# Rounding of the feed-forward weight tiles: subtraction of the magic number and transpose in one PSUM accumulation, scales spread by a product, one clip-and-scale pass

**Trace summary.** The page is one execution under the profiler, slowest core; times in us unless marked ns, Lnnn a source line. Parts: engine busy times, 40 slices in busy tenths (PEclk is TensorE's granted clock), DMA queues, the critical chain, the costliest instruction groups (busy, mean ns, idle before and its releaser), DMA issues.

```text
span 873.3 us, 12207 instructions
## 1 busy us (share of the span) xinstructions
PE 768.7 (88%) x3816; PEld 586.8 (67%) x3824; DVE 608.5 (70%) x1102; ACT 442.2 (51%) x1083; POOL 330.1 (38%) x298
## 2 busy tenths in 40 slices
PE   2788887766676968999999999999999999999998
PEld 1566666552243556777787777877777877777775
DVE  5999879966888755765666756667656666656655
ACT  2645444442443446556555556655565656545520
POOL 2445456544766545233322333322333223224320
PEclk9799999887988989999999999999999999999999
DMA  8633233126000003310312202103103102000002
GB/s 295 207 121 109 92 114 113 49 87 203 0 1 1 1 28 82 109 37 14 108 25 61 59 24 84 48 12 84 48 12 108 36 0 61 13 1 1 1 1 96
DMA packets 52234, 55.60 MB, mean 64 GB/s; under 512 B 7576, under 2 KB 33304, under 8 KB 52192
## 3 DMA queue, kind: packets, MB, share of 16 engines
q1 hardware_dynamic: 52192, 55.09, 20.2%
HBM read 44.59 MB, written 10.49 MB: 63 GB/s over the span
## 4 chain that ended last, share of the span: by engine, by line
PE 56%; ACT 3%; DVE 2%; POOL 1%; issue 1%; DVEq 0%; ACTq 0%; POOLq 0%
PE c_q L170 6%; PE c_q L168 6%; PE c_q L169 6%; PE c_ot L1495 6%; PE c_o L168 6%; PE c_o L169 6%; PE c_o L170 6%; PE c_s L1482 6%; PE c_pt L1489 3%; ACT pr L1265 1%; POOL wo_lo L1250 1%; DVE nmax L1343 0%; ACT pT L1272 0%; DVE oT_lo L1354 0%; PE c_o L1609 0%
## 5 line engine op out<-in xcount | busy, mean ns | idle before, releaser
L1219 POOL TENSOR_TENSOR pn<-pr,rinv 128x512 f32<-128x512 f32 x64 | 66.6, 1040 | 335.8 <-DVE rinv L1350 335.8
L1265 ACT ACTIVATE pr<-sc_m,nmax 128x128 f32<-128x128 f32 x256 | 99.7, 391 | 111.8 <-DVE nmax L1345 111.8
L168 PE MATMUL c_o<-wo_hi,oT_hi 128*128 128x512 f32 x256 | 107.8, 421 | 3.3 <-DVE oT_lo L1354 3.3
L169 PE MATMUL c_o<-wo_lo,oT_hi 128*128 128x512 f32 x256 | 102.0, 398 | 0.0
L170 PE MATMUL c_o<-wo_hi,oT_lo 128*128 128x512 f32 x256 | 101.7, 397 | 0.0
L168 PE MATMUL c_q<-xT_hi,split 128*128 128x512 f32 x240 | 99.5, 415 | 0.0
L170 PE MATMUL c_q<-xT_hi,split 128*128 128x512 f32 x240 | 94.7, 395 | 0.0
L169 PE MATMUL c_q<-xT_lo,split 128*128 128x512 f32 x240 | 94.1, 392 | 0.0
L1482 PEld LDWEIGHTS c_s<-raw 128*128 128x128 f32 x512 | 67.4, 193 | 31.4 <-issue 31.3
L146 POOL TENSOR_TENSOR r_sin<-r_swap,tab 128x512 f32<-128x512 f32 x64 | 82.3, 1286 | 9.2 <-ACT r_swap L141 8.5
L151 DVE TENSOR_TENSOR r_cos<-c_q,tab 128x512 f32<-128x512 f32 x60 | 41.5, 691 | 62.9 <-ACT r_swap L141 62.9
(11 more groups left out here) (257 smaller groups left out, 1844.9 us busy)
## 6 DMA issues: line engine op xcount, KB each, us to landing
raw<-in_L_xattn_wq_dram SPq DMA_DIRECT2D x32, 256.0 KB, 4.6
wo_raw<-in_L_xattn_wo_dram SPq DMA_DIRECT2D x28, 256.0 KB, 2.7
kt_scratch<-k_rot SPq DMA_DIRECT2D x16, 256.0 KB, 2.1
v_scratch<-v_out SPq DMA_DIRECT2D x16, 256.0 KB, 2.3
raw<-kt_scratch SPq DMA_DIRECT2D x8, 512.0 KB, 3.7
raw<-v_scratch SPq DMA_DIRECT2D x8, 512.0 KB, 5.0
raw<-in_L_ffn_w_down_dram SPq DMA_DIRECT2D x8, 344.0 KB, 3.7
raw<-in_L_ffn_w_gate_dram SPq DMA_DIRECT2D x10, 256.0 KB, 4.2
```

The lines of the kernel that those rows point to most:

```text
L168: pe.matmul(out_ap, lhs[0], rhs[0], start=start, stop=False)
L169: pe.matmul(out_ap, lhs[0], rhs[1], start=False, stop=False)
L1219: pool.tensor_tensor(pn[:, :, :], pr[:, :, :], rinv[:, :].unsqueeze(2).broadcast_to([P, R, S]), ALU.mult).then_inc(s_nrm, 1)
L1265: last = act.activation(pr[:, h, :], sc_m[:, h, :], ACT.Exp, bias=nmax[:, 1, h:h + 1], scale=L1_SCALE, accum_out=rsum[:, h:h + 1])
```

**Timings so far.**

- time, median of 3 runs: 876.67 us (873.44 to 877.1)
- the profiled execution's own time, and its span: 875.12 us, 873.3 us
- PE busy in the span: 768.7 us (88%)
- DVE busy: 608.5 us (70%)
- ACT busy: 442.2 us (51%)
- POOL busy: 330.1 us (38%)

**Computes.**

```python
x = x + tanh(g_xattn[0]) * _L0_xattn_ref(ctx, ctx, _layernorm(x))
x = x + tanh(g_ffn[0]) * _L0_ffn_ref(_layernorm(x), w_gate, w_up, w_down)
x = x + tanh(g_xattn[1]) * _L1_xattn_ref(_layernorm(x), ctx, ctx, mask, wq, wk, wv, wo)
x = x + tanh(g_ffn[1]) * _L1_ffn_ref(_layernorm(x), ...)

def _quant_elem(x, mbits):          # mbits = 1 for weights: largest value 6
    e = maximum(floor(log2(maximum(abs(x), 2.0 ** -30))), 0)
    step = exp2(e - mbits)
    return clip(round(x / step) * step, -max_norm, max_norm)
def _mx_quant(x, mbits):            # for each block of 32
    scale = exp2(floor(log2(amax)) - 2)
    return _quant_elem(x / scale, mbits) * scale
def _L0_ffn_ref(x, w_gate, w_up, w_down):   # w_gate, w_up: 1376 x 512; w_down: 512 x 1376
    inter = silu(_mx_quant(x, 3) @ _mx_quant(w_gate, 1).T) * (_mx_quant(x, 3) @ _mx_quant(w_up, 1).T)
    return _mx_quant(inter, 3) @ _mx_quant(w_down, 1).T
```

**Patch.** The subtraction of the grid moves into PSUM: PE transposes the sum in f32 (a product with the identity, `is_transpose`) and accumulates onto it the negated grid, transposed by a product with the bf16 identity. The scales are copied to bf16, transposed, and spread over the 32 elements of each block by a product with a 0/1 matrix (`w_spread`) into a second bank, from which ACT copies them to where the weights will stand. DVE then clips and multiplies in one pass from PSUM into the same place. A tile goes in 2 parts (gate and up) or 3 (down). POOL's division and the rounding now work in place on 5 raw buffers. The block maximum of a later tile now stands behind the first of these passes in DVE's order. The mask is loaded and turned into limits in the feed-forward stage instead of the first; its buffer holds a third `w_m` meanwhile.

```diff
-                w_u = alloc(st, "w_u", [P, 2, WQ], F32)
-                w_m = alloc(st, "w_m", [P, 2, WQ], BF16)
-                w_q = alloc(st, "w_q", [P, 2, WQ], BF16)
+                WB = 3
+                RB = 5
+                w_more = alloc(st, "w_more", [P, RB - 3, WQ], F32)
+                w_x = [w_raw[:, i, :] for i in range(3)] + [w_more[:, i, :] for i in range(RB - 3)]
+                w_m = [buf[:, :] for buf in (alloc(st, "w_m0", [P, WQ], BF16), alloc(st, "w_m1", [P, WQ], BF16))]
+                w_m.append(mask_lim[:, :, :].rearrange("p b s -> p (b s)").bitcast(BF16)[:, 0:WQ])
                 NB = INTER // BLK
-                w_amax = alloc(st, "w_amax", [P, NB], F32)
                 w_s = alloc(st, "w_s", [P, 3, NB], F32)
                 w_rs = alloc(st, "w_rs", [P, 3, NB], F32)
+                w_s16 = alloc(st, "w_s16", [P, WB, NB], BF16)
+                w_sT = alloc(st, "w_sT", [NB, 2, P], BF16)
+                w_spread = alloc(st, "w_spread", [NB, INTER], BF16)
...
-                bw = [bank(st, f"a_bw{i}", [P, 1024], BF16) for i in range(2)]
+                b_wq, b_ws = bank(st, "a_bwq", [P, 512], F32), bank(st, "a_bws", [P, 512], F32)
...
+                def part_dst(t, p):
+
+                    if t < IC:
+                        return wguT[:, p, :, t * P:t * P + tile_rows(t)]
+                    return wdT[:, 4 * p:min(4 * p + 4, IC - 1), (t - IC) * P:(t - IC + 1) * P]
...
+                def part_src(t, p, bank_ap):
+
+                    dst = part_dst(t, p)
+                    return by_chunk(bank_ap[:, :])[:, 0:dst.shape[1], 0:dst.shape[2]]
+
+                def part_chunks(t, p):
+
+                    if t < IC:
+                        return [(c * P, (p * C + c) * P, P) for c in range(C)]
+                    return [((i - 4 * p) * P, i * P, ILAST if i == IC - 1 else P) for i in range(4 * p, min(4 * p + 4, IC))]
...
-                        need(sp, s_wu, t - 2)
-                        need(sp, s_wsc, t - 2)
+                        need(sp, s_wT, parts_done(t - RB))
...
-                        if t == 1:
-                            for b in range(B):
-                                sp.dma_start(mask_lim[:, b, :], mask[b]).then_inc(s_mask, 16)
...
-                        need(pool, s_wq, t - 1)
-                        pool.tensor_tensor(w_view(w_u[:, t % 2, :], t), w_view(w_raw[:, t % 3, :], t),
+                        pool.tensor_tensor(w_view(w_x[t % RB], t), w_view(w_x[t % RB], t),
...
+                    act.activation(w_spread[:, :].rearrange("p (n k) -> p n k", k=BLK),
+                                   ident[0:NB, 0:NB].unsqueeze(2).broadcast_to([NB, NB, BLK]), ACT.Copy).then_inc(s_tg, 1)
...
-                        need(act, s_wq, t - 1)
-                        act.activation(w_m[0:r, t % 2, 0:n], w_u[0:r, t % 2, 0:n], ACT.Abs, scale=GRID).then_inc(s_wabs, 1)
+                        need(act, s_wT, parts_done(t - WB))
+                        need(act, s_wsm, t - WB + 1)
+                        act.activation(w_s16[0:r, t % WB, 0:nb], w_s[0:r, t % 3, 0:nb], ACT.Copy).then_inc(s_ws16, 1)
+                        act.activation(w_m[t % WB][0:r, 0:n], w_x[t % RB][0:r, 0:n], ACT.Abs, scale=GRID).then_inc(s_wabs, 1)
+
+                    def scales_back(t, p):
+                        if p >= parts(t):
+                            return
+                        act.wait_ge(s_wsT, part_no(t, p) + 1)
+                        dst, rest = part_dst(t, p), part_rest(t, p)
+                        last = act.activation(dst, part_src(t, p, b_ws), ACT.Copy)
+                        if rest is not None:
+                            last = act.activation(rest, by_chunk(b_ws[0:ILAST, :])[:, (IC - 1) % 4, :], ACT.Copy)
+                        last.then_inc(s_wsTc, 1)
...
+                        scales_back(t - 2, 0)
...
-                        w = t - W0 - 2
-                        if 0 <= w < NT:
-
-                            r = tile_rows(w)
-                            act.wait_ge(s_wT, w + 1)
-                            if w < IC:
-                                act.activation(wguT[:, :, :, w * P:w * P + r],
-                                               bw[0][:, :].rearrange("p (j c i) -> p j c i", j=2, c=C)[:, :, :, 0:r],
-                                               ACT.Copy).then_inc(s_wTc, 1)
...
+                        scales_back(t - 2, 1)
...
+                        scales_back(t - 2, 2)
+                        if 0 <= t - 1 < NT:
+                            r, nb = tile_rows(t - 1), blocks_of(t - 1)
+                            act.wait_ge(s_wsm, t)
+                            need(act, s_wsT, parts_done(t - 3))
+                            act.activation(w_sT[0:nb, (t - 1) % 2, 0:r], bs[0:nb, P:P + r], ACT.Copy).then_inc(s_wsmc, 1)
...
-                        m = w_m[0:r, t % 2, 0:n]
+                        m = w_m[t % WB][0:r, 0:n]
                         dve.wait_ge(s_wabs, t + 1)
-                        a = mark(dve.tensor_scalar(m, m, 1.5 * GRID, None, ALU.max))
-                        if t + 2 < NT:
-                            block_max(t + 2)
-                        return a
+                        return mark(dve.tensor_scalar(m, m, 1.5 * GRID, -1.0, ALU.max, ALU.mult))
 
                     def onto_grid(t, a):
                         r, n = tile_rows(t), blocks_of(t) * BLK
-                        u = w_u[0:r, t % 2, 0:n]
+                        u = w_x[t % RB][0:r, 0:n]
                         dve.wait_ge(s_dve, a)
-                        return mark(dve.scalar_tensor_tensor(u, u, -6.0, w_m[0:r, t % 2, 0:n], ALU.max, ALU.add))
-
-                    def off_grid(t, a):
-                        r, n = tile_rows(t), blocks_of(t) * BLK
-                        dve.wait_ge(s_dve, a)
-                        need(dve, s_wT, t - 1)
-                        rounded_at[0] = mark(dve.tensor_tensor(w_q[0:r, t % 2, 0:n], w_u[0:r, t % 2, 0:n], w_m[0:r, t % 2, 0:n],
-                                                               ALU.subtract))
-                        return rounded_at[0]
-
-                    def to_weights(t, a):
-                        u = w_view(w_q[:, t % 2, :], t)
-                        dve.wait_ge(s_dve, a)
-                        dve.scalar_tensor_tensor(u, u, 6.0, scale_view(w_s[:, t % 3, :], t), ALU.min,
-                                                 ALU.mult).then_inc(s_wq, 1)
-
-                    rounded_at = [0]
+                        dve.scalar_tensor_tensor(u, u, -6.0, w_m[t % WB][0:r, 0:n], ALU.max, ALU.subtract).then_inc(s_won, 1)
+
+                    def to_weights(t, p):
+
+
+                        if p >= parts(t):
+                            return
+                        dve.wait_ge(s_wT, part_no(t, p) + 1)
+                        dve.wait_ge(s_wsTc, part_no(t, p) + 1)
+                        dst, rest = part_dst(t, p), part_rest(t, p)
+                        last = dve.scalar_tensor_tensor(dst, part_src(t, p, b_wq), 6.0, dst, ALU.min, ALU.mult)
+                        if rest is not None:
+                            last = dve.scalar_tensor_tensor(rest, by_chunk(b_wq[0:ILAST, :])[:, (IC - 1) % 4, :], 6.0, rest,
+                                                            ALU.min, ALU.mult)
+                        last.then_inc(s_wTc, 1)
...
+                        to_weights(t - 2, 0)
+                        if 0 <= w < NT - 2:
+                            block_max(w + 2)
                         if 0 <= b2 < B:
 
                             dve.wait_ge(s_sim, b2 + 1)
                             c = mark(dve.tensor_reduce(sm[:, 0:1], bs[:, 0:P], AX_X, ALU.max))
                         if 0 <= w < NT:
-                            a = onto_grid(w, a)
+                            onto_grid(w, a)
...
-                        if 0 <= w < NT:
-                            a = off_grid(w, a)
...
-                        if 0 <= w < NT:
-                            to_weights(w, a)
...
+                        to_weights(t - 2, 1)
...
-                        if t == 3:
-
-                            dve.wait_ge(s_mask, 16 * B)
-                            link(dve, dve.tensor_scalar(mask_lim[:, :, :], mask_lim[:, :, :], 0.0, None, ALU.not_equal))
-                            dve.tensor_scalar(mask_lim[:, :, :], mask_lim[:, :, :], 0.5, 2.0 * BIG, ALU.subtract, ALU.mult)
-
+                        to_weights(t - 2, 2)
...
+                    def transpose_scales(t):
+
+                        if 0 <= t < NT:
+                            r, nb = tile_rows(t), blocks_of(t)
+                            pe.wait_ge(s_ws16, t + 1)
+                            pe.wait_ge(s_tg, 3)
+                            need(pe, s_wsmc, t)
+                            pe.matmul(bs[0:nb, P:P + r], w_s16[0:r, t % WB, 0:nb], ident16[0:r, 0:r],
+                                      start=True, stop=True).then_inc(s_wsm, 1)
+
+                    def transpose_weights(t, p):
+
+
```

(89 more changed lines are left out.)

**After the run.** New time over old: 1.0237, so slower.

The changed kernel takes 896.39 us (median of 4 runs, 893.95 to 898.98) against 875.99 us before: a ratio of 1.0237, 95% interval 1.0192 to 1.0283. It is slower by about 20 us. The profiled executions have spans of 892.3 and 873.3 us, 19.0 us apart, and all of that arises in the first stage. Two marks show it: the first and the last of the eight products into `a_bo`, and the first transpose of the next stage (`b_it`).

What follows compares the result with a forecast made beforehand. The prediction took the first stage's early steps to be bound by a ring between PE and VectorE; +16 us there, -8 us in later steps and -1 us for the mask gave +7 us: 884 us, range 866 to 897.

Steps and rivals of the forecast that it cites:

- the early steps: First-stage steps with scores, where PE and VectorE form a ring: seven laps, 2.3 us more each, about +16 us.
- the mask: Two passes over the mask leave the first stage for the next: -1 us net, as an estimate.
- the ring between PE and VectorE: First stage: PE's next `a_bo` waits for `sim_n`, which VectorE reaches from the row maximum; lap from 11.2 to 13.5 us.
- VectorE's part from the row maximum to `sim_n`: VectorE's half of a lap: 5.96 us, less the 1.21 us subtraction and 1.20 us clip-and-scale, leaves 3.55 us.
- the later steps: First-stage steps without scores: VectorE drops two passes, gains two or three short ones; 1.2 us less a tile, -8 us.
- The rival: First stage: laps overlap better, VectorE's 145 of 159 busy us binds, 15 us drop out, near 863 us; faster 0.27.

**Why the prediction had the direction and the main cause, but not the size.**

Forecast: 884 us, slower by about 7 us, as the sum of +16 us for the early steps, -8 us for the later ones and -1 us for the mask. Measured: slower by 20 us (896.39 against 875.99 us).

**The main cause, right.** The forecast said that the block maximum and the first pass out of PSUM, put ahead of the row maximum, would lengthen the ring between PE and VectorE, because that pass waits for ScalarE's copy of the scales. It does: VectorE stood idle 2.66 us for the copy in one such lap, and the row maximum started 5.0 us after its scores instead of at once. A lap between two products into `a_bo` grew from 11.24 to 12.74 us, 10.5 us in seven. With only the block maximum moved back ahead of that pass the lap was 11.27 us and the kernel took 885.96 us, 10.4 of the 20 us given back. The five laps that were at the full granted clock in both got 1.06 us shorter on average; seven times that, 7.4 us, is an estimate of what the order itself gave back. The other 3 us go with PE's clock, which was 0.88 and 0.87 in two laps of the changed kernel and 1.00 in all seven with the block maximum moved back.

**The early steps were put too high,** at 2.3 us a lap (16 us) instead of 1.5 (10.5 us). The forecast sized the pieces that it added well: 0.6 us for ScalarE's copy, 0.74 and 1.21 us for VectorE's pass and block maximum, and the trace has 0.58, 0.69 and 1.21 us. But VectorE's part from the row maximum to `sim_n` was taken to keep its other passes at their old length, and the pass that puts the tile onto the grid took 2.23 us in the lap of the kernel before that the forecast was read from and 1.22 us in the same lap after. Before, it began while GpSimd was still dividing a tile (67.52 to 69.43 us); after, that division had ended at 75.40 us, 2.0 us ahead of the pass. So from the row maximum to `a_bo` it took 80.00 - 77.24 = 2.76 us, where the forecast put 3.55 us behind the block maximum. The clock does not explain the growth of the laps: two of seven were at a lower clock before as well as after, and those at 1.00 grew from 10.94 to 12.41 us on average.

**The step that failed: the later steps,** forecast at -8 us, since VectorE drops two passes there and PE's products fit PE's idle time. They took 5.4 us more (85.5 us from the last `a_bo` to the next stage, against 80.2). VectorE's passes did go, and more than forecast: it was busy 52.6 us there instead of 66.1. The stretch got longer all the same. Counted on PE, it went from 58.4 us busy, 13.0 us of waits and a last wait of 8.7 us for the next stage to 71.3, 10.2 and 4.1 us: PE's work grew by 12.9 us and its waits gave way by 7.4. PE's products would indeed have fitted the waits of the old order: most of them (all but the transposes of the scales and 4 or 7 spreading products a tile), put alone into the kernel before, on data that nothing waits for, made it 876.39 us, a ratio of 1.0006 (0.9995 to 1.0018), and brought these 13.0 us of waits down to 2.9. In the changed kernel the waits are not free to be filled, because PE waits for the outcome of its own products: 4.8 us for ScalarE's copies of the transposed scales and 5.4 us for VectorE's passes into `wdT`, which must leave a bank before PE writes it again. Two changes of these waits alone, on top of the block maximum moved back, shortened this part from 85.5 to 81.6 us: a third bank for the rounded tile (883.06 us) and the copy of the scales ahead of the split of the value weights (879.62 us).

**Left out of the sum: the start.** The first `a_bo` came 3.15 us later; with most of PE's added products alone in the kernel before it came 2.55 us later, so that is mostly PE's work, ahead of the ring, where PE has no waits to hide it.

**The mask** was put at -1 us. From the first transpose of the next stage to the end both kernels took 675.2 us, so its two passes cost nothing visible there; what the leaving of the two (0.91 and 1.65 us) gave in the first stage was not measured by itself.

**The rival** was that VectorE's busy 145 of 159 us binds, so that 15 us of removed work show as time (876.67 - 15 is 861.7 us; the forecast says 863). VectorE's busy time fell to 107 us in the same stretch and the kernel got slower. A VectorE that was busy nine tenths of the time was not the limit by that: what counted was where its passes stood.

What stays open: with all three remedies the kernel is still 0.44% (0.30 to 0.58%) above the one before; 3.1 us of the start are the largest part seen.

**What to carry to other kernels.**

Before work is taken off a full engine, look for the ring that passes through it: what counts is what stands between the arrival that starts a lap and the result that the other engine waits for, in the written order, and not the busy share. A new pass that waits for a third engine belongs behind the work that is ready, not ahead of it. Products that fit an engine's idle time when nothing depends on them can still cost their length when the engine must wait for their outcome before it may go on.

**What the runs showed of the hardware.**

Less work on PE did not make the kernel faster, and left it at a lower clock. Without the f32 transposes it took 898.61 us (898.12 to 898.87) where the changed kernel took 896.39 us (893.95 to 898.98); PE waited 14.4 us for `sim_n` in the seven laps instead of 8.9, and the granted clock from 42 to 118 us was 0.89 instead of 0.96. PE's timeline in a lap of that run shows what it costs:

```profile
95.57 1.57 PE L824 MATMUL a_bo<-raw,sim_n 128*128 128x512 f32 x2 [2.28 <-DVE sim_n L733]
96.15 1.41 PE L168 MATMUL a_bv<-split,xT_hi 128*128 128x512 f32 x1
97.37 0.63 PE L169 MATMUL a_bv<-split,xT_hi 128*128 128x512 f32 x1
97.79 0.63 PE L170 MATMUL a_bv<-split,xT_lo 128*128 128x512 f32 x1
```

After the wait of 2.28 us the products follow each other at 97.79 - 97.37 = 0.42 us, the lower of the two clock levels (1.2 GHz); in the changed kernel two such products, at 84.17 and 84.41 us, are 0.24 us apart, at the level of 2.4 GHz. Six of the seven laps of that run were at 0.87 or 0.88, two in the changed kernel. With the block maximum moved back ahead of the pass PE waited 2.1 us in all for `sim_n` and the granted clock was 1.00 in that stretch. The length of a wait alone does not decide it: in the kernel before, a wait of 2.29 us ended at 73.99 us, and the products behind it were 0.23 us apart, in a lap at 1.00. The Trainium skill, in "TensorE: Matmul & The Clock Gate", Part 1, says that "the default state is throttled, and activity releases the throttle"; these rows agree, in that the lower level follows a wait and the products of that run are 0.24 us apart again from 99.75 us on.

One VectorE addition of two f32 tiles in SBUF (`k_rot`, 128x512) took 3.04 us where the next one took 0.69 us. The changed kernel, VectorE and then GpSimd:

```profile
173.64 3.04 DVE L756 TENSOR_TENSOR k_rot<-r_cos,r_sin 128x512 f32<-128x512 f32 x1 [0.73 <-POOL r_sin L498]
...
185.04 0.69 DVE L756 TENSOR_TENSOR k_rot<-r_cos,r_sin 128x512 f32<-128x512 f32 x1 [0.74 <-POOL r_sin L498]
```

```profile
173.63 2.51 POOL L470 TENSOR_TENSOR w_more<-w_more,w_rs 128x1376 f32<-128x1376 f32 x1
```

The long one began 0.01 us after a GpSimd division of 2.51 us and ended 0.54 us after it. The pass that puts a tile onto the grid (128x1024, two inputs in SBUF) shows the same in the eight early steps of the kernel before: 1.21 us where no GpSimd division ran, and 1.36, 1.47, 1.78, 2.12, 2.23, 2.37 and 2.38 us where it began with 0.29, 0.39, 0.70, 1.05, 1.15, 1.29 and 1.29 us of a division still to run. In the early steps of the changed kernel no division runs beside it, and it takes 1.21 or 1.22 us. The Trainium skill, in "SBUF — State Buffer", under "Who interferes with whom", has VectorE instructions with two SBUF inputs contend with GpSimd's reads, the later one being blocked; the two lengths fit that, 2.51 + 0.69 being 3.2 us.
